# Routing of a gated attention and expert layer: one count over eight tiles, low weights and row product in another order

**Trace summary.** How to read it: one execution, slowest core, us unless ns; L and a number is a source line. 1 busy time by engine, 2 the same in 40 slices (tenths; PEclk the granted TensorE clock), 3 DMA queues, 4 the chain that set the end, 5 groups by cost and what they waited for, 6 DMA issues and landing times.

```text
span 132.4 us, 2574 instructions
## 1 busy us (share of the span) xinstructions
PE 101.0 (76%) x771; PEld 82.1 (62%) x771; DVE 97.3 (73%) x273; ACT 62.6 (47%) x140; POOL 84.2 (64%) x109
## 2 busy tenths in 40 slices
PE   4986995989996729915949999999999999960000
PEld 4742453646765719504729999999899999950000
DVE  5769999999989885797225788887868888741063
ACT  3042599797955065000047666676655656410000
POOL 6289999999998030384877587777775445445000
PEclk9999999999999655897799999999999999995555
DMA  3899950000000006400021211111101000100582
GB/s 110 186 324 364 356 205 11 2 0 0 5 2 0 0 0 193 129 2 0 20 57 42 59 45 58 41 40 44 47 25 32 20 22 23 32 19 34 145 247 84
DMA packets 10653, 10.01 MB, mean 76 GB/s; under 512 B 1773, under 2 KB 9072, under 8 KB 10640
## 3 DMA queue, kind: packets, MB, share of 16 engines
q1 hardware_dynamic: 8144, 7.09, 17.3%
q0 software_dynamic: 1248, 2.10, 5.4%
q10 hardware_dynamic: 1248, 0.66, 1.7%
HBM read 7.22 MB, written 3.08 MB: 78 GB/s over the span
## 4 chain that ended last, share of the span: by engine, by line
PE 44%; DVE 17%; issue 12%; DMA 9%; POOL 8%; ACT 7%; ACTq 1%; POOLq 0%; DVEq 0%
PE banks L1147 5%; PE banks L1156 5%; PE banks L1149 4%; PE banks L1148 4%; PE banks L985 4%; PE banks L1166 4%; DMA xg<-x_rows,rows 4%; POOL xg L454 4%; DMA y_pairs<-y_rows 3%; PE banks L1168 3%; ACT probsT L506 3%; PE banks L913 3%; PE banks L970 3%; PE banks L1050 3%; DVE in_lane L771 2%
## 5 line engine op out<-in xcount | busy, mean ns | idle before, releaser
L460 POOL DMA_INDIRECT y_rows<-y,block_rows x23 | 22.9, 996 | 15.0 <-DVE y L884 11.9
L454 POOL DMA_INDIRECT xg<-x_rows,rows x16 | 16.3, 1018 | 6.1 <-issue 3.7
L366 POOL TENSOR_TENSOR w<-w_raw,w 128x1088 fp32r<-128x1088 f32 x8 | 19.8, 2514 | 0.2
L872 DVE SCALAR_TENSOR_TENSOR h<-silu,share,banks 128x352 f32<-128x352 f32 x23 | 13.3, 580 | 6.2 <-ACT silu L576 5.1
L1147 PE MATMUL banks<-w,xg_hi 128*128 x46 | 16.6, 361 | 0.0
L877 DVE TENSOR_TENSOR h_lo<-banks,h_hi 128x384 fp32r<-128x384 f32 x23 | 12.8, 558 | 5.2 <-ACT h_hi L580 5.2
L580 ACT CAST h_hi<-banks 128x384 fp32r<-128x384 f32 x23 | 11.0, 478 | 9.0 <-PE banks L1156 9.0
L1149 PE MATMUL banks<-w,xg_lo 128*128 x46 | 14.8, 323 | 0.0
L1148 PE MATMUL banks<-w,xg_hi 128*128 x46 | 14.8, 323 | 0.0
L1166 PE MATMUL banks<-w,h_hi 128*128 x69 | 14.1, 312 | 0.8 <-DVE y L884 0.8
L576 ACT ACTIVATE silu<-banks 128x352 f32<-128x352 f32 x23 | 10.7, 465 | 7.8 <-PE banks L1149 7.8
(11 more groups left out here) (165 smaller groups left out, 228.1 us busy)
## 6 DMA issues: line engine op xcount, KB each, us to landing
w_raw<-experts_w SPq DMA_DIRECT2D x4, 960.0 KB, 8.5
x_rows<-xn SPq DMA_DIRECT2D x4, 256.0 KB, 2.9
y_pairs<-y_rows SPq DMA_DIRECT2D x4, 128.0 KB, 3.0
y_pairs<-y_rows ACTq DMA_DIRECT2D x4, 128.0 KB, 3.7
out<-x SPq DMA_DIRECT2D x4, 128.0 KB, 2.1
w_raw<-experts_tail SPq DMA_DIRECT2D x4, 96.0 KB, 8.5
y_rows<-y,block_rows POOLq DMA_INDIRECT x23, 2.3
x<-x SPq DMA_DIRECT2D x2, 128.0 KB, 2.4
```

Of the source, the lines that this page charges most:

```text
L366: pool.tensor_tensor(w[:, e, 1], w_raw[:, e, 1], f32(w[:, e, 0]), ALU.subtract).then_inc(w_lo_ready, 1)
L454: pool.indirect_dma_start(xg[:, g], None, x2_rows, bass.IndirectOffsetOnAxis(rows[:, g:g + 1], 0)).then_inc(gathered[g % LANDINGS], 16)
L460: pool.indirect_dma_start(y_rows, bass.IndirectOffsetOnAxis(block_rows[:, b:b + 1], 0), y[:, b % SCATTERED], None, bounds_check=PAIRS_ALL ...
L872: dve.scalar_tensor_tensor(h[:, b % 2, 0:FF], silu[:, b % 2], share[:, b:b + 1], banks[:, GU_BANK + 2 * (b % 2) + 1, 0:FF], ALU.mult, ALU. ...
```

**Old kernel.**

| | before |
|---|---|
| time, median of 3 (lowest to highest) | 135.54 us (134.3 to 136.07) |
| the profiled execution's own time | 134.1 us |
| its span | 132.4 us |
| TensorE (matmuls) busy | 101.0 us, 76% |
| VectorE busy | 97.3 us, 73% |
| GpSimd busy | 84.2 us, 64% |
| ScalarE busy | 62.6 us, 47% |
| router's second matmuls to third gather landed | 49.5 to 68.7 us of the span |

**Task.**

```python
# x: (4, 256, 128); ctx: (4, 64, 64); 16 heads of 8; 8 experts of width 352, top 2
x = x + tanh(g_xattn) * xattn(layernorm(x), ctx, Wq, Wkv, Wo)

def ffn(xf):                                   # xf = layernorm(x), 1024 tokens
    logits = xf @ switch_w.T + switch_b
    topw, sel = top_k(logits, 2)
    we = sum(one_hot(sel, 8) * softmax(topw)[:, :, None], axis=1)
    h = silu(einsum('td,efd->tef', xf, gate_w)) * einsum('td,efd->tef', xf, up_w)
    return einsum('ted,te->td', einsum('tef,edf->ted', h, down_w), we)

x = x + tanh(g_ffn) * ffn(layernorm(x))
```

**Modification.** The second layernorm's moments of group 0 are aggregated ahead of `heads(NB - 2)`, and the addition of epsilon moves from VectorE to GpSimd, ahead of the power. GpSimd makes the low weights of the eighth expert after the first of the two powers. ScalarE copies the transposes of group 1 before it normalises group 0, and takes the tanh of both groups at once. The counts are made once for all eight tiles, so that three matmuls give the ranks where eight did. The comparison of the blocks' experts runs over integers, with the first column of limits zero, and one step less. On TensorE the row product stands ahead of the register load, the shares' product comes right after that load, and five warming products follow it where ten stood between them.

```diff
-WARM = (6, 8, 10)
+WARM = (6, 8, 5)
...
-            for e in range(E):
+            for e in range(E - 1):
...
             def ln2_rstd(g):
+                pool.wait_ge(mv2_ready, g + 1)
+                pool.tensor_scalar(var_eps[:, of_group(g)], mv[:, of_group(g), 1], EPS, None, ALU.add).then_inc(var2_ready, 1)
                 pool.wait_ge(var2_ready, g + 1)
...
-            for g in range(NG):
-                ln2_rstd(g)
...
+            ln2_rstd(0)
+            lo_weights(E - 1)
+            ln2_rstd(1)
...
-                pool.tensor_tensor(experts_f[:], passed_2[:, :, 0], passed_2[:, :, 1], ALU.add).then_inc(experts_f_ready, 1)
-                pool.wait_ge(experts_f_ready, 1)
-                pool.tensor_scalar(experts_i[:], experts_f[:], -1.0, None, ALU.add).then_inc(experts_ready, 1)
+                pool.tensor_tensor(experts_i[:], passed_2[:, :, 0], passed_2[:, :, 1], ALU.add).then_inc(experts_ready, 1)
...
             x1T_copy(0)
             act.activation(table_scrap[:], tanh_g[:], ACT.Silu)
+            x1T_copy(1)
             ln2(0)
-            tanh_of_gap(0)
-            x1T_copy(1)
             ln2(1)
-            tanh_of_gap(1)
+            tanh_of_gaps()
...
             ln2_statistics(0)
+            ln2_moments(0)
             heads(NB - 2)
-            ln2_moments(0)
...
             logits_mean(0)
+            ln2_shift(0)
             residual(1)
             ln2_statistics(1)
             ln2_moments(1)
             logits_mean(1)
-            ln2_shift(0)
             router(0)
             highest(0)
             indices(0)
-            counts(0)
             ln2_shift(1)
             router(1)
             highest(1)
             indices(1)
-            counts(1)
+            counts()
             lanes()
...
-                pe.wait_ge(reached_ready, NG)
-                for g in range(NG):
-                    dst = banks[:, RANK_BANK, g * E:(g + 1) * E]
-                    pe.matmul(dst, below_b[:], reached[:, g, 1:], start=True, stop=False)
-                    pe.matmul(dst, above_b[:], reached[:, g, 0:E], start=False, stop=False)
-                    pe.matmul(dst, ones_b[:], reached[:, 1, 0:E] if g == 0 else reached[:, 0, 1:], start=False, stop=True)
-                dst = banks[:, RANK_BANK, NG * E:(NG + 1) * E]
-                pe.matmul(dst, ones_b[:], reached[:, 0, 0:E], start=True, stop=False)
-                pe.matmul(dst, ones_b[:], reached[:, 1, 0:E], start=False, stop=True).then_inc(rank_done, 1)
+                pe.wait_ge(reached_ready, 1)
+                pe.matmul(banks[:, RANK_BANK, 0:E], below_b[:], reached[:, 1:], start=True, stop=False)
+                pe.matmul(banks[:, RANK_BANK, 0:E], above_b[:], reached[:, 0:E], start=False, stop=True)
+                pe.matmul(banks[:, RANK_BANK, E:2 * E], ones_b[:], reached[:, 0:E], start=True, stop=True).then_inc(rank_done, 1)
...
+            rows_by_lane()
             pe.wait_ge(experts_ready, 1)
             _, expert = nc.values_load_multi_w_load_instructions(
...
-            rows_by_lane()
+            sums_by_lane()
             keep_warm(WARM[2])
-            sums_by_lane()
```

More of the change, by code:

```diff
@@ L110, in build @@
         ones_b = sb("ones_b", [P, P], BF16)
-        nothing = sb("nothing", [P, E * GT])
+        nothing = sb("nothing", [P, E * NT])
         minus_half = sb("minus_half", [P, GT])
@@ L150, in build @@
         is_top = sb("is_top", [P, 2, NT, E])
[L151 to L154, removed]
+        chosen = sb("chosen", [P, E, NT])
+        upto = sb("upto", [P, E, NT])
+        reached = sb("reached", [P, 1 + E], BF16)
+        rank_e = sb("rank_e", [P, NT, E])
         rank_k = sb("rank_k", [P, 2, NT, E])
@@ L167, in build @@
         beyond = sb("beyond", [1, BLOCKS, E])
[L168 to L171, removed]
+        passed = sb("passed", [1, BLOCKS, E], I32)
+        passed_4 = sb("passed_4", [1, BLOCKS, E // 2], I32)
+        passed_2 = sb("passed_2", [1, BLOCKS, E // 4], I32)
         experts_i = sb("experts_i", [1, BLOCKS], I32)
@@ L244, in build @@
         limits_ready, beyond_ready = sem("limits_ready"), sem("beyond_ready")
-        bases_ready, passed_ready, experts_f_ready, experts_ready, groups_ready = sem("bases_ready"), sem("passed_ready"), sem("experts_f_ready"), sem("experts_ready"), sem("groups_ready")
+        bases_ready, passed_ready, experts_ready, groups_ready = sem("bases_ready"), sem("passed_ready"), sem("experts_ready"), sem("groups_ready")
         rows_done, rows_ready, block_rows_ready = sem("rows_done"), sem("rows_ready"), sem("block_rows_ready")
@@ L395, in _ @@
             pool.wait_ge(iotas_ready, 5)
-            pool.tensor_copy(limits_f[:], limits[:]).then_inc(limits_ready, 1)
+            pool.tensor_copy(limits_f[:, :, 1:], limits[:, :, 1:]).then_inc(limits_ready, 1)
+            pool.memset(limits_f[:, :, 0:1], 0.0).then_inc(limits_ready, 1)
             pool.wait_ge(below_set, 2)
@@ L405, in ln2_rstd, with expert_starts @@
             def ln2_rstd(g):
+                pool.wait_ge(mv2_ready, g + 1)
+                pool.tensor_scalar(var_eps[:, of_group(g)], mv[:, of_group(g), 1], EPS, None, ALU.add).then_inc(var2_ready, 1)
                 pool.wait_ge(var2_ready, g + 1)
                 pool.tensor_tensor(rstd[:, of_group(g)], var_eps[:, of_group(g)], minus_half[:], ALU.pow).then_inc(rstd2_ready, 1)
-            for g in range(NG):
-                ln2_rstd(g)
[L412 to L416, removed]
+            ln2_rstd(0)
+            lo_weights(E - 1)
+            ln2_rstd(1)
+            def expert_starts():
+                pool.wait_ge(topi_ready, NG)
+                pool.tensor_scalar(expert_at[:], top_i[:, :, 0:2].rearrange("p t k -> p k t"), float(BLOCK), None, ALU.mult).then_inc(expert_at_ready, 1)
             def experts_of_blocks():
@@ L421, in experts_of_blocks @@
                 pool.wait_ge(bases_ready, 1)
-                pool.wait_ge(limits_ready, 1)
+                pool.wait_ge(limits_ready, 2)
                 pool.tensor_tensor(beyond[:], limits_f[:], bases[:].unsqueeze(1).to_broadcast([1, BLOCKS, E]), ALU.subtract).then_inc(beyond_ready, 1)
@@ L437, in shares_in_parts @@
             def shares_in_parts():
-                pool.wait_ge(tanh_ready, 2 * NG)
+                pool.wait_ge(tanh_ready, 2)
                 pool.wait_ge(half_g_ready, 1)
@@ L461, in scatter @@
                                         bounds_check=PAIRS_ALL - 1, oob_is_err=False).then_inc(scattered[b % SCATTERED], 16)
-            for g in range(NG):
-                expert_starts(g)
+            expert_starts()
             experts_of_blocks()
@@ L544, in ln2, with tanh_of_gaps @@
                 ins.then_inc(x2_ready, 1)
[L546 to L549, removed]
+            def tanh_of_gaps():
+                act.wait_ge(gap_ready, NG)
+                act.activation(tanh_gap[:, 0], gap[:], ACT.Tanh, scale=0.5).then_inc(tanh_ready, 1)
+                act.activation(tanh_gap[:, 1], gap[:], ACT.Tanh, scale=-0.5).then_inc(tanh_ready, 1)
             x1T_copy(0)
             act.activation(table_scrap[:], tanh_g[:], ACT.Silu)
+            x1T_copy(1)
             ln2(0)
-            tanh_of_gap(0)
-            x1T_copy(1)
             ln2(1)
-            tanh_of_gap(1)
+            tanh_of_gaps()
             act.wait_ge(groups_ready, 1)
@@ L613, in _ @@
             dve.memset(nothing[:], 0.0)
-            dve.memset(reached[:, :, 0:1], 0.0)
+            dve.memset(reached[:, 0:1], 0.0)
             dve.memset(ones[:], 1.0)
@@ L624, in bn_statistics, with aggregate @@
                 ins.then_inc(stats_sem, 1)
-            def aggregate(tiles, count, stats_sem, mv_sem, i, var_sem):
+            def aggregate(tiles, count, stats_sem, mv_sem):
                 dve.wait_ge(stats_sem, count)
@@ L632, in aggregate @@
                 ins.then_inc(mv_sem, 1)
-                dve.wait_ge(mv_sem, i + 1)
-                some = slice(tiles[0], tiles[-1] + 1)
-                dve.tensor_scalar(var_eps[:, some], mv[:, some, 1], EPS, None, ALU.add).then_inc(var_sem, 1)
             def normalise(tiles, dst, dst_sem):
@@ L645, in ln1_moments @@
                 bn_statistics(UNITS[u], stats_ready)
-                aggregate(UNITS[u], u + 1, stats_ready, mv_ready, u, var_ready)
+                aggregate(UNITS[u], u + 1, stats_ready, mv_ready)
+                dve.wait_ge(mv_ready, u + 1)
+                some = slice(UNITS[u][0], UNITS[u][-1] + 1)
+                dve.tensor_scalar(var_eps[:, some], mv[:, some, 1], EPS, None, ALU.add).then_inc(var_ready, 1)
             def ln1(u):
@@ L693, in ln2_moments @@
             def ln2_moments(g):
-                aggregate(range(g * GT, (g + 1) * GT), g + 1, stats2_ready, mv2_ready, g, var2_ready)
+                aggregate(range(g * GT, (g + 1) * GT), g + 1, stats2_ready, mv2_ready)
             def ln2_shift(g):
@@ L733, in indices, with counts @@
                 ins.then_inc(topi_ready, 1)
-            def counts(g):
+            def counts():
```

(26 more changed lines are left out.)

**Outcome.** New time over old: 0.9716, so faster.

The kernel after takes 130.94 us (median of 10 runs, 129.83 to 132.98), beside 134.86 us for the kernel before in the same number of runs. The ratio is 0.9716 with a 95% interval from 0.9667 to 0.9765, so 3.9 us, or 2.8%, were gained. The profiled execution has a span of 128.3 us where it had 132.4.

What follows compares the result with a forecast made beforehand. One chain of small steps between attention and experts was taken to set the end. Gains of 2.0 + 1.8 + 0.85 - 0.05 = 4.6 us take 135.5 to 130.9; predicted 131.0 us, range 129.2 to 133.3.

Steps and rivals of the forecast that it cites:

- Epsilon and the low weights: Before the second residual: VectorE's 1.87 us epsilon addition waits for GpSimd; moving it and the aggregation gains about 2.0 us.
- The transposes' copy: Before the router's matmuls: of 2.47 us after the transposes only the copy's 0.6 us are left, 1.8 us gained.
- The counts: After the router: group 0's work is done by then; one count costs 0.2 us more, three rank products give back 0.15.
- The register load: Between row masks and their product: TensorE's 0.85 us load leaves the chain; its new place has slack.
- The fear that GpSimd's sums over integers would delay the first gather: At the first gather: GpSimd's integer sums could delay it by some tenths of a microsecond.
- The clock: At the experts' start: five warming products may leave half clock, costing 4 us (134.9); short loss possible, full one unlikely.

**Why the prediction came true in its time, and where its steps did not.**

**The main cause.** The kernel became faster because the chain of small steps between attention and the first gather got shorter: from the start of the third sequence's heads to the first gather it took 25.79 us before and takes 20.71 after, 5.08 us less. Of these, 1.63 us were gained up to the second residual (the wait for GpSimd's low weights), 2.57 from there to the last count (the copy, the shift and the counts), and 0.88 from there to the first gather (the register load and the ranks). These ways are read from one traced execution of each kernel. About 1.5 us of it were lost again in the profiled execution, as the experts' first products ran at TensorE's half clock (granted 0.50, 1.2 GHz), and 0.4 us were won in the last stores and loads. With 0.2 us from an earlier start that is, but for 0.1 us, the 4.1 us by which the span fell; the medians fell by 3.9.

**Epsilon and the low weights: forecast 2.0 us, right in its mechanism, with a miss beside it.** It was read that a four-number addition on VectorE, 1.87 us long where its twin took 0.17, waited for GpSimd's low weights. With only this addition moved to GpSimd, and the aggregation ahead of the heads, the way from the heads to the second residual fell by 2.44 us and the kernel took 133.0 us beside 135.29 (ratio 0.986). With the addition left on VectorE, and the last low weights moved so that GpSimd stood idle beside it, it took 0.17 us. The step that failed said that the last low weights could stand at 40 to 43 us, "where GpSimd would otherwise idle": idle GpSimd, but not idle neighbours. There they hold the next VectorE instruction that reads two tiles from SBUF, `mean_part`, for 1.26 us instead of 0.19, and the second residual with it. In the kernel after only 1.63 of the 2.44 us are left by this; with `mean_part` moved behind the second moments the residual began 5.23 us after the heads instead of 5.96. In two other executions of kernels that are equal up to there (the one with ten warming products, the one with the copy put back) `mean_part` began just as the low weights ended, was not held, and the way was 5.14 us. The Trainium skill's SBUF — State Buffer, under Who interferes with whom, says that a VectorE instruction with two SBUF inputs contends with a GpSimd instruction that reads SBUF, and that the one that comes second is blocked until the first ends; the trace agrees for the low weights, as `mean_part`, the second to start, ended 0.05 us after them. It does not agree for GpSimd's second power, a short instruction that reads SBUF too: VectorE's additions and products over two SBUF tiles took their usual 0.19 us beside it (the section on the hardware shows it). And `var_eps`, held in the kernel before, has only one tile as input, so two inputs are not the only mark of an instruction that can be held.

**The transposes' copy: forecast 1.8 us, nearly right in size, wrong in what the chain became.** It was forecast that the router's second matmuls stay on the chain behind a 0.6 us copy. They left it. They ended at 45.98 us, before VectorE asked for them at 46.76: the chain moved onto VectorE, and every step of group 0 was then on it. Their clock did not decide this. They took 1.03 us at full clock for 1.85 us at half clock before, but in the execution with ten warming products they took 1.52 us, still ended at 46.51 us, before VectorE asked at 46.80, and the way from the second residual to the last count was the same, 7.09 us for 7.08. With everything but the merging of the counts this way fell from 9.65 us to 7.91, by 1.74. The copy alone put back behind the first normalisation cost only 1.13 us (8.21 for 7.08), because the change had also put group 0's shift ahead of the second residual: ScalarE then began that normalisation 1.03 us after the residual began, for 2.48 us before, and even behind it the copy was early. The gains of the copy and of the shift overlap: with the copy early, moving group 0's mean part and shift back behind the second moments made this way 0.03 us longer (7.11 for 7.08).

**The counts: forecast at nothing, and that step failed.** The forecast let the first group's count leave into a wait that would have hidden it anyway, and priced the merging at a loss of 0.05 us (0.2 us for the larger count, 0.15 back from the ranks). But with the matmuls off the chain there is no such wait, and the count stood on the chain. With the counts alone made by group again the way to the last count is 0.83 us longer, and the ranks' eight products add 0.17: merging them gained 1.00 us. This holds only while the copy stands early. With the copy put back VectorE waits 1.03 us for the matmuls, and group 0's count, 0.94 us long, would fit into that wait (an estimate; no run put both back).

**The register load: forecast 0.85 us, measured 0.71.** The gap ahead of the row product fell from 0.85 us to 0.14. The way from the last count to the first gather is 8.55 us in the kernel before and with epsilon moved alone, and 7.67 to 7.72 with the load behind the product and three products for the ranks; with eight products for the ranks it is 7.84. The fear that GpSimd's sums over integers would delay the first gather did not come true: in both kernels it follows VectorE's row numbers by the same 0.84 us of issue.

**The clock: named as the way to lose, and it was lost in part.** It was said that five warming products might not bring the clock back, and a short loss was held possible. The reading behind it was off: in the kernel before, the clock came back at 64.5 us not in the tenth warming product but in the seventh (it began at 64.27 us, the eighth at 64.60). The ten products, and the stretch in which the granted clock rose:

```profile
61.57 3.89 PE L1043 MATMUL banks<-w 128*128 128x512 f32 x10
...
64.40:64.50 0.10, 0.10 (x2) 0.10 (x1) 0.00 (x0) 0.00 (x0) 0.10 (x1) 0.62 0.00 0
```

In the profiled execution of the kernel after the clock fell shortly after 57 us and came back shortly after 67, and from the experts' first product to the first h_hi (ScalarE's first cast of what they give) it took 4.23 us instead of 2.68. Ten products brought it back between 62 and 63 us but held up the gathered rows' transposes, which took back 1.08 us of those 1.55.

**So the sum was nearly right by parts that cancelled.** In the traces 5.1 us were gained up to the first gather where 4.6 were forecast: 1.63 us for 2.0 at the low weights, 1.74 for 1.8 at the copy, 1.00 for a loss of 0.05 at the counts, 0.71 for 0.85 at the register load. The clock took 1.5 of them. That the forecast of 131.0 us met the measured 130.94 so closely is in part luck: the gain was 3.9 us and not 4.6, but it was taken from a kernel before that measured 134.86 us in these runs and 135.54 when the forecast was made.

**Left open.** Whether the first products find full clock differs between kernels that differ by a microsecond in their timing: with ten products last, three of four profiled executions had it; with five, two of four. No run put back the register load or the sums over integers alone; the 0.71 us of the load are read from the gap ahead of the row product. One trace for each kernel can't say how often the kernel after loses the 1.5 us.

**What to carry to other kernels.**

A tiny VectorE instruction that ends just when a long GpSimd instruction ends may well be held by it; its twin elsewhere in the trace gives the price, and a run with one of the two moved shows it. Before moving the long instruction, read which VectorE instructions will then run beside it: here those held were one with two SBUF inputs and an addition with one, while statistics over SBUF tiles were not. When a wait on the chain goes, ask which engine's own list becomes the chain: steps that were priced at nothing because they fitted into the wait are on it now. And where a stage begins behind a pause of TensorE, a microsecond won ahead of it can be given back at half clock, so judge a small change by the ways between marks in the trace and not by the span.

**What the runs showed of the hardware that was not expected.**

- The start of the stage before the change moves by itself: the third sequence's heads began between 36.65 and 39.77 us in profiled executions of kernels that do nothing different up to there.
- Not every GpSimd instruction holds VectorE. The second power in the kernel after (45.24 to 46.29 us) reads two SBUF tiles, and VectorE's instructions with two SBUF inputs beside it ran at their usual length; so did they beside the second power in the kernel before (46.98 to 47.99 us):

```profile
45.24 1.05 POOL L409 TENSOR_TENSOR rstd<-var_eps,minus_half 128x4 f32<-128x4 f32 x1
...
45.43 0.19 DVE L717 TENSOR_TENSOR logits<-scaled,swb 128x32 f32<-128x32 f32 x1
```

- Not every VectorE instruction is held by the low weights. In the kernel before, the statistics over SBUF tiles took 0.87 us for four beside them (from 35.79 us) and 0.87 us away from them (from 45.41 us), while `var_eps` took 1.87 us and 0.17.
- Whether the chain's long wait falls on `mean_part` depends on the phase of two engines: in the kernel with ten warming products, equal to the kernel after up to there, the low weights ended at 42.45 us and `mean_part` began at 42.33 and took 0.19.
